# The phase of 8 batches moved from last to first in a fused feature-interaction and tower kernel

### Which function is being tuned?

```python
e = jnp.stack([tbl_f[ids[:, f]] for f in range(39)], axis=1)     # (1024, 39, 16)
h = e
for W in (W0, W1):                                   # 128 outputs each
    Hout, P, _ = W.shape
    Wr = W[:, :, 0].reshape(Hout, 39, h.shape[1])
    h = jnp.einsum('bfd,bqd,hfq->bhd', e, h, Wr)
    outs.append(h)
z = jnp.sum(jnp.concatenate(outs, axis=1), axis=2)   # (1024, 256)
h = jnp.concatenate([z, dense_ctx], axis=1)
h = jnp.maximum(h @ W_top1 + b_top1, 0.0)
h = jnp.maximum(h @ W_top2 + b_top2, 0.0)
y = h @ W_top3
```

### What does the change do?

The list of phases begins with the phase of one group (8 batches), and the five phases of three groups (24 batches) follow. All else is derived from the list. The first phase then needs gathers 0 and 1, where it needed gathers 0 to 4; the phases' counts of gathers go from 5, 5, 5, 5, 4, 2 to 2, 5, 5, 4, 5, 5. The batches, the matmul shapes in a group and the orders inside a phase stay.

```diff
--- before.py
+++ after.py
@@ -22,7 +22,7 @@
 BIG = 25
 
 
-PHASES = (3, 3, 3, 3, 3, 1)
+PHASES = (1, 3, 3, 3, 3, 3)
 GROUP = 8
```

### What did one profiled run look like?

How to read it: one execution, slowest core, us unless ns; L and a number is a source line. 1 busy time by engine, 2 the same in 40 slices (tenths; PEclk the granted TensorE clock), 3 DMA queues, 4 the chain that set the end, 5 groups by cost and what they waited for, 6 DMA issues and landing times.

```text
span 83.6 us, 1552 instructions; the slowest of 8 cores (81.9 to 83.6 us)
## 1 busy us (share of the span) xinstructions
PE 75.9 (91%) x597; PEld 67.1 (80%) x597; DVE 36.3 (43%) x84; ACT 30.4 (36%) x60; POOL 39.5 (47%) x58
## 2 busy tenths in 40 slices
PE   4999997079998999999999999999999799999980
PEld 1365992079677999999899989999997699999950
DVE  1583279584409808912880495079216120000010
ACT  3200060326325046742792476367415720001420
POOL 3498999899988998899899200000000000000000
PEclk9999999965579999999999999999999999999999
DMA  0789985182173128210399400000000000000000
GB/s 13 117 162 261 258 174 110 9 275 24 4 223 100 8 20 292 24 12 3 78 305 365 107 15 0 0 0 4 0 0 8 0 0 0 0 0 0 8 0 0
DMA packets 2313, 6.22 MB, mean 74 GB/s; under 512 B 1003, under 2 KB 1148, under 8 KB 2178
## 3 DMA queue, kind: packets, MB, share of 16 engines
q1 hardware_dynamic: 1446, 5.87, 24.9%
q0 software_dynamic: 832, 0.24, 4.1%
q10 hardware_dynamic: 28, 0.01, 0.0%
HBM read 6.09 MB, written 0.00 MB: 73 GB/s over the span
## 4 chain that ended last, share of the span: by engine, by line
PE 72%; DMA 9%; POOL 7%; ACT 3%; issue 3%; DVE 2%; DVEq 0%
PE b_l L553 31%; PE b_l L583 11%; PE b_g L566 7%; DMA xg<-in_table,idx 7%; POOL xg L294 6%; PE b_arr L538 5%; PE b_arr L472 3%; PE b_x L530 2%; DMA misc<-in_misc 2%; PE b_x L529 2%; PE b_g L503 2%; PE b_g L593 2%; PE b_l L503 1%; ACT g_sb L437 1%; PE b_x L544 1%
## 5 line engine op out<-in xcount | busy, mean ns | idle before, releaser
L294 POOL DMA_INDIRECT xg<-in_table,idx x26 | 32.2, 1239 | 6.4 <-issue 4.5
L553 PE MATMUL b_l<-w,prod 117*128 117x128 f32 (+1 forms) x224 | 30.8, 281 | 0.3 <-DVE prod L368 0.3
L553 PEld LDWEIGHTS b_l<-w,prod 117*128 117x128 f32 (+1 forms) x224 | 27.6, 191 | 1.5 <-issue 1.2
L368 DVE TENSOR_TENSOR prod<-arr,b_arr 117x384 f32<-117x384 f32 (+3 forms) x42 | 19.6, 504 | 20.8 <-ACT arr L425 18.2
L437 ACT ACTIVATE g_sb<-b_g 128x480 f32<-128x480 f32 (+1 forms) x11 | 9.8, 985 | 3.9 <-PE b_g L566 3.9
L425 ACT ACTIVATE arr<-b_arr 117x384 f32<-117x384 f32 (+1 forms) x18 | 7.8, 454 | 8.2 <-PE b_arr L538 7.5
L538 PE MATMUL b_arr<-x_parts,sels 128*117 128x384 f32 (+1 forms) x30 | 9.7, 385 | 0.0
L583 PE MATMUL b_l<-g_sb,w 128*128 128x128 f32 x78 | 9.0, 276 | 0.0
L583 PEld LDWEIGHTS b_l<-g_sb,w 128*128 128x128 f32 x78 | 8.8, 192 | 0.1
L472 PE MATMUL b_x<-warm 128*128 128x512 bf16 x12 | 5.5, 630 | 1.2 <-DVE warm L300 1.2
L566 PE MATMUL b_g<-xd,h_t 64*128 64x160 f32 x64 | 6.0, 315 | 0.6 <-ACT h_t L432 0.4
(11 more groups left out here) (78 smaller groups left out, 71.9 us busy)
## 6 DMA issues: line engine op xcount, KB each, us to landing
w<-in_w SPq DMA_DIRECT2D x3, 640.0 KB
wt<-in_wt SPq DMA_DIRECT2D x1, 1026.0 KB
w_raw<-in_w SPq DMA_DIRECT2D x1, 819.0 KB
w<-in_w SPq DMA_DIRECT2D x1, 576.0 KB
small<-in_small SPq DMA_DIRECT2D x1, 544.0 KB, 7.9
small<-in_small SPq DMA_DIRECT2D x1, 480.0 KB, 6.0
xg<-in_table,idx POOLq DMA_INDIRECT x26, 4.5
sels_raw<-in_sels SPq DMA_DIRECT2D x1, 298.2 KB, 8.4
```

The source lines that it names most:

```text
L294: pool.indirect_dma_start(xg[:, j, :], None, table, bass.IndirectOffsetOnAxis(ap=idx[0:KG, j:j + 1], axis=0)).then_inc(s_gather[p], 16)
L368: dve.tensor_tensor(prod[0:K, at % PROD_RING, 0:N], arr[p % 2][i][0:K, 0:N], b_arr[(ARRS * p + j) % BANKS][0:K, 0:N], ALU.mult).then_inc(s ...
L553: m = pe.matmul(b_l1[p % 2][:, g * H:(g + 1) * H], prod[0:K, at % PROD_RING, g * P:(g + 1) * P], w0[0:K, n * H:(n + 1) * H], start=(n == 0 ...
```

### What were the times without the change?

| | |
|---|---|
| Time, median of 3 runs | 85.52 us (85.46 to 85.9) |
| Profiled execution | 85.47 us, span 83.6 us |
| Spans of the 8 cores | 81.9 to 83.6 us |
| Mean granted TensorE clock | 0.958 to 0.959 of full speed on every core |
| PE busy | 75.9 us (91%) |
| DVE / ACT / POOL busy | 36.3 / 30.4 / 39.5 us |
| PE's share of the chain that ended last | 72% |

### Faster or slower?

The edit cost 6.3% of the run time.

The order with 8 batches first took 90.77 us (median; 90.51 to 90.96) against 85.49 us before: a ratio of 1.063, with a 95% interval of 1.058 to 1.068. It is slower by 5.3 us. Forecast were 85.8 us with a range up to 87.5.

What follows compares the result with a forecast made beforehand. TensorE was taken to bound the kernel where the phases run, so idle time at both ends counted: 1.5 - 0.5 - 0.8 = 0.2 us more, with a lopsided clock risk. Predicted 85.8 us, range 84.6 to 87.5.

Steps and rivals of the forecast that it cites:

- side risk: From 24 us, where the thin phase begins: thin matmul work could hold the clock low longer, 1 to 3 us, chance one in four.
- The step on the start: Before the first phase: waiting for two gathers instead of five gives 0.3 us, as ScalarE needs the small fields too.
- the shorter pick: At the start, the pick of the first phase, now 8 batches: gives about 0.2 us.
- the seam: After the first phase: about 2.1 us from pick to first product, covered by 8 batches instead of 24; 1.5 us more idle.
- the end: Last phase: one wait of about 0.8 us for the last h copy remains, result copy mostly hidden; 0.8 us taken back.
- The forecast's case for a faster kernel: Shorter idle before 17 us spares the clock drop, or the end gives back 2.0 us: 84.2 us; faster 0.27.

### Why was the prediction wrong?

**The main cause is the clock, and it was filed as a side risk.** The change made the kernel 5.3 us slower (90.77 against 85.49 us). Both kernels run warm matmuls, matmuls of zeros whose result is not used, in TensorE's early waits. With the wait for the small fields filled by 13 more of them, the clock of the new order never fell and that of the old one on one core only; the new order took 82.57 us and the old one 82.48 us. The 5.3 us between the orders thus shrink to 0.1 us. In both orders as they stand the granted clock falls to one half (1.2 GHz) around the end of the wait of about 3 us before the transposes, or up to 2.6 us later. In the old order it is full again at 22 to 24 us on the eight cores. In the new order it is full again only at 35 to 37 us: on the slowest core at about 37 instead of 24 us, 13 us more at 1.2 GHz. Behind the warm matmuls it is given 8 batches, paced by the handovers to ScalarE and VectorE, and then the thinly filled start of the next phase.

**Two things make up the late rise, and one is open.** First, the early rise was missed. In the old order the clock was back before the five warm matmuls ended on seven cores (24.0 and 24.05 us on the slowest) and 0.2 us after on the eighth, so the 24 batches behind them did not bring it back; in the new order it was not back when they ended (23.33 us on the slowest). Up to there TensorE's matmuls differ in the pick alone, 8 batches in 0.97 us against 24 batches in 1.01 us. Whether this was what missed the rise is not shown: no run changed the pick alone. Second, once missed, the rise came late: 13 to 15 us after the warm matmuls with the thin work behind them, but 0.1 to 1.9 us after them on six cores, and over 6 us after them on two, when the old order had only three warm matmuls and so ended them earlier.

**By the sum of the slowest core:** from first arrangement to tower it went from 43.96 to 49.76 us, 5.80 us more. With the wait filled, on two cores that began alike and kept the full clock, the two orders differ by 0.83 us there (44.78 against 43.95 us). The other 4.97 us are the clock. That the filled kernels' times differ by 0.1 us only is due to the slowest cores of the old order: one of them waited for rows whose gather took 5.9 us from issue to use, another began 0.5 us later.

**The step that failed** is the one that took the clock to be back at about 24 us in the likeliest case, gave a later rise one chance in four, and sized it at 1 to 3 us. It rose late on all eight cores of the profiled execution and cost 5 us. The forecast had read that the clock rose at 24 us, just as the first thick phase began, but treated this as a point in time that the change would inherit. It is the outcome of what TensorE does, as three runs showed: with 8 warm matmuls instead of 5 ahead of the thin phase, 27 of 48 mean clocks were 0.95 or more, against 3 of 56 with five, and half of the executions took 87.9 to 88.4 us, the others 92.0 us; with 8 warm matmuls spread over the thin stretch the clock was full again at 27.5 to 30.5 us, and the time fell by 1.4 us to 89.35 us although work was added; with 3 warm matmuls instead of 5 in the old order, where a phase of 24 batches follows them, six of eight cores still had the full clock by 25.5 us and the kernel lost only 0.6%. The Trainium skill, page "TensorE: Matmul & The Clock Gate", section "What's actually happening", puts it so: "the default state is throttled, and activity releases the throttle." These traces agree, if activity is not read as the recorded busy share: from 24 to 36 us in the new order TensorE counted as busy for 11.99 us at the half clock. They show about 7 us at the low clock before (83.6 us x (1 - 0.959) x 2 = 6.9 us on core 7) and 17 to 21 us after (86.8 us x (1 - 0.902) x 2 = 17.0 us on core 0, 21.1 us on core 2).

**The same program shows it core by core.** In another execution of the new order (90.95 us), core 7 was granted 0.958 of the full clock on average and took 81.4 us; the other seven, at 0.879 to 0.884, took 86.4 to 89.1 us.

**The step on the start was right but for the pick:** the wait for five gathers was hardly more than that for the small fields. It was forecast to give 0.3 us and the shorter pick 0.2; the first arrangement came 0.72 us earlier, of which 0.4 us is that the small fields' reductions ended at 15.00 instead of 15.40 us, for a reason that is not known, and 0.3 us is the shorter wait, as forecast. The shorter pick gave 0.04 us instead of 0.2: its matmuls have fewer columns, but it took 0.97 against 1.01 us.

**The steps on the seam and the end were about right.** Forecast were 1.5 us more idle at the start, 0.8 us back at the end, net 0.7 us; measured at the full clock, net 0.83 us. Its parts: from first arrangement to the pick behind the first 24-batch phase's fourth product it was 29.28 - 20.36 = 8.92 us in the new order and 24.97 - 20.39 = 4.58 us in the old one. A phase of 24 batches takes 32.72 - 24.97 = 7.75 us from its pick to the next one's, so the 8 batches that only the new order has in this stretch are, by an estimate, 2.6 us of it; the start then cost 8.92 - 4.58 - 2.58 = 1.8 us and the end gave back 0.9 us. It does not show as the idle time that was forecast: TensorE is recorded idle for 0.43 us in this stretch of the new order and 0.30 us in that of the old one, and the cost stands in matmuls that are recorded longer. At the end one wait of 0.63 us stayed, and the last copies of the result hid behind the dense matmuls, as forecast.

**The forecast's case for a faster kernel did not come about.** It hung on a slightly shorter idle stretch sparing the drop of the clock, or on the end giving back 2.0 us, where it gave about 0.9. The stretch shrank from 3.11 to 2.81 us on the slowest cores, and the clock fell on all eight. That the drop was worth avoiding was right: filled outright, the wait gives 3.1 us to the old order (82.48 against 85.61 us).

**A thin phase is not harmful to the clock as such.** Put second, after a phase of 24 and with the clock back before it began, it left the clock full from 24.5 us on; that order took 87.19 us, 1.6 us over the old one. There the clock is not the reason: the copies of g (1.56 us), x and the arrangement stand in the chain ahead of the third phase.

### What carries over to other kernels?

Where the clock row of the profile shows a dip, ask what TensorE does from the dip to the rise, and price a change to that stretch at the lower clock until proven otherwise: here the order with the thick phase first got out of it, and the one with the thin phase first stayed in it. Better still, fill the wait that lets the clock fall: here that was worth 3.1 us in the old order and 8.2 us in the new one, and left 0.1 us between them. To tell a cost of order from a cost of clock, run both orders with the clock held up.

### What did the runs show of the hardware that was not expected?

- PE counted as busy for 11.99 of the 12 us from 24 to 36 us in the new order while the clock stayed at 0.50. The busy share of the page does not tell whether the clock will rise.
- An idle stretch of 2.7 to 2.9 us ahead of the transposes, in the new order, went with a fall to the half clock on all eight cores, from 0.6 us before the transposes began to 2.6 us after.
- Cores with the same program differ in the time of the rise by up to 8.5 us in one execution (21.5 to 30 us, with 8 warm matmuls ahead of the thin phase), and the slowest sets the time; so a kernel near this edge has a spread of 4 us (87.91 to 92.04).
- With the wait filled, in the new order, seven of eight cores were granted 1.000 of the full clock for the whole kernel and one 0.998.
